# A DLRM tower on one core: pair products copied a tile at a time, and a tenth table looked up on TensorE

## What was changed

A tenth table (feature 4, 1,250 rows) is looked up on TensorE for tiles 2 and 3 instead of being gathered. The products of tiles 0 to 2 are signalled once a tile, when both halves are there, and copied from two banks at once, two of the four partition blocks by ScalarE and two by VectorE. Tile 3 is done in parts of 48 and 80 samples, one sample a matmul where there were two, and layer 1's dense part follows both. Feature 6 is transposed in a group of its own. Fill-in matmuls go from nine to seven, and some copies on ScalarE and VectorE change places.

```diff
-HOT_FEATURES = [25, 24, 14, 11, 7, 3, 2, 0, 1]
-HOT_FROM = [0, 0, 0, 0, 0, 0, 1, 1, 1]
+HOT_FEATURES = [25, 24, 14, 11, 7, 3, 2, 0, 1, 4]
+HOT_FROM = [0, 0, 0, 0, 0, 0, 1, 1, 1, 2]
...
-    ON_SCALAR = [[range(3), range(2)]] + [[range(2), range(2)]] * (NT - 1)
-    BUSY = 9
+    PARTS = [[(0, GPT)]] * (NT - 1) + [[(0, 12), (12, GPT)]]
+    BUSY = 7
...
-    SLOTS = [[21, 22, 23, DENSE], [17, 18, 19, 20], [12, 13, 15, 16], [8, 9, 10], [4, 5, 6], [0, 1, 2]]
+    SLOTS = [[21, 22, 23, DENSE], [17, 18, 19, 20], [12, 13, 15, 16], [8, 9, 10], [4, 5], [6], [0, 1, 2]]
...
+        in_two = [grams_all[:, i:i + 2].rearrange("p b g x -> p (b g) x") for i in (0, 2)]
+        IN_BANKS = [[in_two[0]], [in_two[1]], [in_two[0]], [gram[2], in_two[0]]]
...
+        def block_of(t, part, s, rows):
+            first, end = PARTS[t][part]
+            return IN_BANKS[t][part][QUAD * s:QUAD * s + rows, 0:end - first, 0:F]
+
+        def samples(t, part, s):
+            first, end = PARTS[t][part]
+            at = t * P + s * GPT
+            return slice(at + first, at + end)
...
@@ scalar, pairs_out
-                act.wait_ge(gram_done, t * NG + g + 1)
-                for s in ON_SCALAR[t][g]:
+                act.wait_ge(gram_done, PARTS_BY[t] + g + 1)
+                for s in range(0, 2):
...
@@ scalar, its list (tiles 0 to 3)
-            pairs_out(0, 0)
             slots_out(1, 0)
             hot_out(6)
-            pairs_out(0, 1)
+            split_high(8)
+            pairs_out(0, 0)
             slots_out(1, 1)
-            split_high(8)
             hot_out(7)
+            split_high(9)
             slots_out(1, 2)
             h1_out(0)
             hot_out(8)
             slots_out(1, 3)
             slots_out(1, 4)
+            slots_out(1, 5)
+
+            slots_out(2, 0)
             pairs_out(1, 0)
-            slots_out(2, 0)
-            pairs_out(1, 1)
+            hot_out(9)
             slots_out(2, 1)
...
@@ vector, its list
-            pairs_out(0, 0)
...
             nc.vector.tensor_tensor(w1_sum[:], w1_dense[:, 0], w1_dense[:, 1], ALU.add).then_inc(wsum_set, 1)
-            pairs_out(0, 1)
+            pairs_out(0, 0)
             one_hots(8)
             split_low(8)
             lone_product_of(1)
             dense_of(1)
+            one_hots(9)
+            split_low(9)
             h1_out(0)
+            h2_out(0)
             pairs_out(1, 0)
-            h2_out(0)
-            pairs_out(1, 1)
...
@@ tensor, grams
-                if t == NT - 1:
-                    for i in range(GPB):
-                        for half in range(2):
-                            b = samples(t, g, 2 * half).start + 2 * i
-                            two = slice(b, b + 2)
-                            last = nc.tensor.matmul(two_banks[g][P // 2 * half:P // 2 * (half + 1), i, 0:2 * F],
-                                                    vecT[:, two, :].rearrange("p b s -> p (b s)"),
-                                                    vecT[:, two, 0:F], start=True, stop=True)
+                part = g if len(PARTS[t]) > 1 else 0
+                first, end = PARTS[t][part]
+                if len(PARTS[t]) == 1:
+                    first, end = g * GPB, (g + 1) * GPB
+                for i in range(first, end):
+                    for s in range(SPG):
+                        b = samples(t, part, s).start - PARTS[t][part][0] + i
+                        last = nc.tensor.matmul(IN_BANKS[t][part][QUAD * s:QUAD * (s + 1), i - PARTS[t][part][0], 0:F],
+                                                vecT[:, b, :], vecT[:, b, 0:F], start=True, stop=True)
+                if end == PARTS[t][part][1]:
                     last.then_inc(gram_done, 1)
...
@@ tensor, its list
             look_up(8)
             transposes(1, 3)
             transposes(1, 4)
+            transposes(1, 5)
             layer1_pairs(0, 1)
...
             grams(1, 1)
             transposes(2, 1)
+            look_up(9)
             layer1_dense(1)
             layer3(0)
             transposes(2, 2)
             layer1_pairs(1, 0)
             transposes(2, 3)
             transposes(2, 4)
+            transposes(2, 5)
             layer1_pairs(1, 1)
...
             transposes(3, 4)
             layer3(2)
+            transposes(3, 5)
 
             grams(3, 0)
+            grams(3, 1)
             layer1_dense(3)
-            grams(3, 1)
             busy(BUSY, tp[0][:, 0])
             layer1_pairs(3, 0)
             layer1_pairs(3, 1)
```

More of the change, by code:

```diff
@@ L58, in dlrm_tower @@
     BANKS = 4
-    BANK_OF = [[0, 1], [2, 3], [0, 1]]
     NR = QUAD - NV
@@ L82, in dlrm_tower @@
     HS = HP // 16 * 16
-    HOT_BANK = [0, 1, 2, 3, 2, 3, 2, 3, 0]
-    HOT_PAIRS = [0, 0, 0, 0, 0, 0, 0, 0, 1]
+    HOT_BANK = [0, 1, 2, 3, 2, 3, 2, 3, 0, 1]
+    HOT_PAIRS = [0, 0, 0, 0, 0, 0, 0, 0, 1, 1]
     LOADS = 4
@@ L89, in dlrm_tower @@
     PAUSE = 1
-    ON_SCALAR = [[range(3), range(2)]] + [[range(2), range(2)]] * (NT - 1)
-    ON_SCALAR_BY = [len(s) for of_tile in ON_SCALAR for s in of_tile]
-    BUSY = 9
+    PARTS = [[(0, GPT)]] * (NT - 1) + [[(0, 12), (12, GPT)]]
+    PARTS_BY = [sum(len(of_tile) for of_tile in PARTS[:t]) for t in range(NT + 1)]
+    BUSY = 7
     ONES_BY = [sum(HCS[:k]) for k in range(NH + 1)]
@@ L108, in dlrm_tower @@
     GROUPS_BY = [sum(GROUPS[:t]) for t in range(NT + 1)]
-    LONE_GROUP = [5, 3, 3, 3]
+    LONE_GROUP = [6, 3, 3, 3]
     assert all(len(slots_of(t, q)) < 4 for t, q in enumerate(LONE_GROUP)) and set(LONE) <= set(SLOTS[0] + SLOTS[1])
-    AFTER = [[0], [1], [2], [3], [4, 5], []]
+    AFTER = [[0], [1], [2], [3, 4], [5, 6], []]
     assert len(AFTER) == NF and sum(AFTER, []) == list(range(GROUPS[0]))
@@ L192, in dlrm_tower @@
         gram = [grams_all[:, i] for i in range(BANKS)]
-        two_banks = [grams_all[:, 2 * g:2 * g + 2].rearrange("p b g x -> p (b g x)")
-                     .rearrange("p (g x) -> p g x", x=2 * PITCH) for g in range(NG)]
+        in_two = [grams_all[:, i:i + 2].rearrange("p b g x -> p (b g) x") for i in (0, 2)]
+        IN_BANKS = [[in_two[0]], [in_two[1]], [in_two[0]], [gram[2], in_two[0]]]
         mlp = [ps(f"mlp{i}", [P, 4, P]) for i in range(2)]
@@ L356, in free_bank @@
         def free_bank(t, g):
-            return gram[BANK_OF[t][g]].rearrange("p g x -> p (g x)")
+            return gram[2 * (t % 2) + g].rearrange("p g x -> p (g x)")
         def h2_psum(t, n):
@@ L369, in lone_psum, with copy_extra, copy_columns @@
             return tp[(GROUPS_BY[t] + LONE_GROUP[t]) % 2][0:1, 3]
-        def block_of(t, g, s, rows):
-            if t == NT - 1:
[L374 to L383, removed]
-            chunks = NC if j == 0 else NX - NC
[L386 to L392, removed]
+        def block_of(t, part, s, rows):
[5 more added lines that the diff above has]
+            return slice(at + first, at + end)
+        def copy_extra(copy, t, part, s, j):
+            chunks = NC if j == 0 else NX - NC
+            return copy(pairs[QUAD * j:QUAD * (j + 1), 0:chunks, samples(t, part, s)],
+                        block_of(t, part, s, QUAD)[:, :, NK + NC * j:NK + NC * j + chunks].rearrange("p g c -> p c g"))
+        def copy_columns(copy, t, part, s, j):
+            return copy(pairs[QUAD * j:QUAD * j + NV, :, samples(t, part, s)],
+                        block_of(t, part, s, NV)[:, :, j:NK:SPG].rearrange("p g c -> p c g"))
         @block.scalar
@@ L446, in pairs_out @@
                     if j == 1:
-                        act.wait_ge(extra_act, 2 * sum(ON_SCALAR_BY[:t * NG + g + 1]))
-                    for s in ON_SCALAR[t][g]:
+                        act.wait_ge(extra_act, 4 * (PARTS_BY[t] + g + 1))
+                    for s in range(0, 2):
                         last = copy_columns(nc.scalar.copy, t, g, s, j)
@@ L482, in _ @@
             relative(8)
+            relative(9)
             split_high(7)
-            pairs_out(0, 0)
             slots_out(1, 0)
             hot_out(6)
-            pairs_out(0, 1)
+            split_high(8)
+            pairs_out(0, 0)
             slots_out(1, 1)
-            split_high(8)
             hot_out(7)
+            split_high(9)
             slots_out(1, 2)
@@ L505, in _ @@
             slots_out(2, 4)
+            slots_out(2, 5)
+            slots_out(3, 0)
             pairs_out(2, 0)
-            slots_out(3, 0)
-            pairs_out(2, 1)
             slots_out(3, 1)
@@ L514, in _ @@
             slots_out(3, 4)
-            for g in range(NG):
-                pairs_out(3, g)
+            slots_out(3, 5)
+            pairs_out(3, 0)
+            pairs_out(3, 1)
             h1_out(3)
@@ L571, in pairs_out @@
             def pairs_out(t, g):
-                dve.wait_ge(gram_done, t * NG + g + 1)
-                for s in range(len(ON_SCALAR[t][g]), SPG):
+                dve.wait_ge(gram_done, PARTS_BY[t] + g + 1)
+                for s in range(2, SPG):
                     for j in range(2):
@@ L577, in pairs_out @@
                     if j == 1:
```

(26 more changed lines are left out.)

## The program it belongs to

```python
e = jnp.stack([tbl_f[ids[:, f]] for f in range(26)], axis=1)   # 512 x 26 x 128
sd = jnp.einsum('bfd,bd->bf', e, dense_features)
ss = jnp.einsum('bfd,bgd->bfg', e, e)
pairs = ss[:, iu, ju]                        # iu, ju = triu_indices(26, k=1): 325 pairs
h = jnp.concatenate([dense_features, sd, pairs, dense_features], axis=1)
h = jnp.maximum(h @ W_top1 + b_top1, 0.0)    # 607 -> 512
h = jnp.maximum(h @ W_top2 + b_top2, 0.0)    # 512 -> 256
y = h @ W_top3                               # 256 -> 1
```

## The kernel as it stood

| | |
|---|---|
| median of 3 runs | 118.72 us (118.66 to 120.17) |
| profiled execution, its own time / its span | 118.85 us / 116.6 us |
| busy: PE, DVE, ACT, POOL | 103.4, 75.6, 73.4, 72.4 us |
| GpSimd, one gather and the gap behind it | 0.94 and 0.30 us |
| waits in 60 to 104 us: layer 1 (L743) for pair copies on DVE | 0.9 us, once |
| chain: Gram products of tile 3 (L705), with layer 1's dense part (L730, 1.09 us) between the halves | 98.98 to 104.11 us |
| chain: DVE's twelve copies after them, then layer 1 | 104.13, 107.25 us |
| granted TensorE clock | full in all slices |

### Its profile

The page is one execution under the profiler, slowest core; times in us unless marked ns, Lnnn a source line. Parts: engine busy times, 40 slices in busy tenths (PEclk is TensorE's granted clock), DMA queues, the critical chain, the costliest instruction groups (busy, mean ns, idle before and its releaser), DMA issues.

```text
span 116.6 us, 3542 instructions
## 1 busy us (share of the span) xinstructions
PE 103.4 (89%) x1436; PEld 85.5 (73%) x1436; DVE 75.6 (65%) x203; ACT 73.4 (63%) x182; POOL 72.4 (62%) x80
## 2 busy tenths in 40 slices
PE   4498999999988969599999999699996998996992
PEld 4154768778666659399978898589885986996990
DVE  3399999999999999999970176801489112487011
ACT  5983079998855735999937079953499614386111
POOL 3777777777777777867777777777777760000000
PEclk9999999999999999999999999999999999999999
DMA  2999989693476999322202212112222110000000
GB/s 67 287 250 235 240 200 243 149 236 83 109 210 158 216 227 237 79 51 60 56 24 63 55 45 68 51 49 63 55 55 65 48 45 23 6 8 0 0 0 1
DMA packets 6078, 12.00 MB, mean 103 GB/s; under 512 B 2525, under 2 KB 3041, under 8 KB 6046
## 3 DMA queue, kind: packets, MB, share of 16 engines
q1 hardware_dynamic: 3772, 7.10, 24.8%
q0 software_dynamic: 2272, 4.66, 16.4%
q10 hardware_dynamic: 18, 0.02, 0.1%
HBM read 11.62 MB, written 0.00 MB: 100 GB/s over the span
## 4 chain that ended last, share of the span: by engine, by line
DVE 44%; PE 34%; issue 12%; ACT 3%; POOL 2%; DMA 2%; ACTq 1%; DVEq 0%
DVE one_hot L545 30%; PE mlp L743 14%; DVE pairs L391 5%; PE gram L713 5%; DVE hot_part L554 4%; PE gram L705 3%; PE tp L654 3%; DVE pairs L386 2%; POOL emb L336 2%; DMA emb<-in_tbl,ids_sb 2%; ACT w_pair L471 2%; PE gram L685 2%; PE mlp L758 2%; PE tp L758 2%; PE gram L758 2%
## 5 line engine op out<-in xcount | busy, mean ns | idle before, releaser
L336 POOL DMA_INDIRECT emb<-in_tbl,ids_sb x71 | 71.4, 1006 | 22.5 <-issue 21.0
L685 PE MATMUL gram<-one_hot,hot_part 125*128 125x512 f32 (+1 forms) x152 | 38.8, 408 | 0.8 <-DVE hot_part L554 0.8
L545 DVE TENSOR_SCALAR one_hot<-hot_rel 125x512 fp32r<-125x512 f16 (+1 forms) x76 | 34.3, 451 | 4.1 <-ACT hot_rel L403 1.8
L685 PEld LDWEIGHTS gram<-one_hot,hot_part 125*128 125x128 f32 x152 | 28.9, 200 | 8.4 <-DVE hot_part L554 1.9
L431 ACT COPY vecT<-tp 128x384 f32<-128x384 f32 (+3 forms) x29 | 20.3, 787 | 1.5 <-PE tp L654 1.3
L743 PE MATMUL mlp<-pairs,w_pair 128*128 128x128 f32 x160 | 19.1, 276 | 1.9 <-DVE pairs L391 1.9
L743 PEld LDWEIGHTS mlp<-pairs,w_pair 128*128 128x128 f32 x160 | 18.3, 192 | 2.3 <-issue 2.2
L415 ACT CAST hot_part<-hot_tab 125x1024 fp32r<-125x1024 f32 (+2 forms) x9 | 9.4, 1049 | 11.7 <-PE gram L685 7.9
L391 ACT COPY pairs<-gram 27x80 f32<-27x80 f32 x68 | 14.7, 216 | 0.9
L391 DVE COPY pairs<-gram 27x80 f32<-27x80 f32 x60 | 14.5, 241 | 0.9
L713 PE MATMUL gram<-vecT 128*32 128x26 f32 x768 | 11.1, 194 | 3.0 <-issue 1.3
(11 more groups left out here) (49 smaller groups left out, 67.4 us busy)
## 6 DMA issues: line engine op xcount, KB each, us to landing
hot_tab<-in_tbl SPq DMA_DIRECT2D x7, 448.0 KB
emb<-in_tbl,ids_sb POOLq DMA_INDIRECT x71, 3.1
hot_tab<-in_tbl SPq DMA_DIRECT2D x2, 560.0 KB
w_dense<-in_W_top SPq DMA_DIRECT2D x2, 256.0 KB
w<-in_W_top SPq DMA_DIRECT2D x1, 512.0 KB
hot_tab<-in_tbl SPq DMA_DIRECT2D x7, 52.0 KB
dense<-in_r_dense_features SPq DMA_DIRECT2D x1, 256.0 KB, 7.9
hot_tab<-in_tbl SPq DMA_DIRECT2D x2, 65.0 KB
```

Source lines behind the costliest of these rows:

```text
L336: nc.gpsimd.indirect_dma_start(emb[:, t % 2, COLD.index(f), :], None, tables[f], bass.IndirectOffsetOnAxis(ids_sb[:, t, f:f + 1], 0)).then ...
L545: nc.vector.tensor_scalar(one_hot_of(k, c), hot_rel[:, k % RELS, 0:wide(k)], float(c), None, ALU.is_equal).then_inc(one_hot_set, 1)
L685: last = nc.tensor.matmul(hot_psum(k), hot_part[:, k % 2, part, c, :], one_hot_of(k, c), start=(part, c) == steps[0], stop=(part, c) == st ...
```

## Forecast, written ahead of the run

VectorE was to set the pace until about 60 us, then nearly saturated TensorE to 99, then a serial end. Terms 2.1 + 1.3 + 1.0 + 0.7 + 0.8 - 1.0 - 0.8 gave +4.1, 122.8 us; forecast 122.2, range 119.2 to 124.3.

## Measured

The edit cost 4.7% of the run time.

The changed kernel took 125.11 us (median, 124.22 to 126.13) beside 119.03 us for the kernel before: 1.0469 times as long, 95% interval 1.036 to 1.0578. The profiled execution took 124.22 us with a span of 122.4 us, 5.8 us over the span before.

A forecast was written before the change was run, and what follows sets the result against it.

The forecast's parts named there:

- the forecast's +4.1 us: Whole kernel: the summed gains and losses, giving 122.8 us; the forecast was set at 122.2 because other engines may hide stalls.
- TensorE is nearly saturated, so the look-up is paid: TensorE, 60 to 99 us: twenty look-up steps take 3.1 us; less two transposes and a 0.9 us wait, +2.1 us.
- The sixth group stalls TensorE for a copy: Feature 6's transpose waits for a PSUM buffer before layer 1's second half, +1.3 and +1.0 us; bare in tile 3, +0.7.
- The gather wait that vanishes gives back 1.0 us, the longer copies take 0.5: Earlier gathers remove a 1.0 us TensorE wait; in tile 2, whole-tile copies starting after all products add about 0.5 us.
- Tile 0 loses 0.3 us, and VectorE sets the pace until about 60 us: Early stage: VectorE's one-hot matrices and product copies set the pace; whole-tile copies add 0.3 us of waiting in tile 0.
- The end gets 0.8 us shorter: Tile 3's serial end: layer 1's dense part (1.09 us) moves behind the products, against slightly longer copies, -0.8 us.

## Looking back

### Why the forecast had the direction right and the size wrong

The forecast was 122.2 us (119.2 to 124.3); measured were 125.11 us, 4.7% slower than before.

**Main cause.** The change puts work and waits on TensorE, which was already busy for 36 of the 39 us from 60 to 99 us, and it lengthens holes in which TensorE waits for nothing that the profile shows. Between the two traces, the tenth table's steps (2.5 us, less a wait that they fill) set TensorE back 1.7 us on the way to tile 1's layer 1. Feature 6, now a transpose group of its own (the sixth), adds waits of 0.70 and 0.78 us ahead of layer 1's second halves of tiles 0 and 1, and 0.9 us ahead of tile 3's products. The hole in tile 0's Gram products grew from 1.28 to 3.04 us, and behind it the granted clock stood at 0.57 from 50 to 54 us, so the eighth look-up took 4.67 us instead of 3.72. Runs agree that no single part carries it. Whole-tile copies alone cost 1.2%. With the tenth table added the kernel was 3.4% slower than before, with the transpose group of one vector instead 4.9%, and with tile 3's parts (48 and 80 samples, one sample a matmul) instead 6.0%. The full change, with all of them, cost 4.7%. So the costs do not add. The traces suggest why: part of each is a hole, sometimes with a fall of the clock behind it, and one part of the change can move or remove the hole of another.

Step by step between the two traces, the forecast's +4.1 us became +5.8: tile 0 cost 0.9 us more than forecast, the gather and copies of tile 2 cost 0.9 more, and the end gained 0.7 less, while the look-up and the sixth group cost 0.4 less each. The first three are the steps that failed.

**"TensorE is nearly saturated, so the look-up is paid": right.** But its steps were mis-sized. I drew a line between 112 ns for 128 columns and 203 ns for 384, and got 157 ns for 256; the twenty steps ran from 73.84 to 76.32 us, 124 ns each. The 203 ns came from a run of ten whose last step was counted to its end; by the start of what follows, twenty steps of 384 columns took 3.57 us, 179 ns each. TensorE also stood 0.50 us for ScalarE's copy of the looked-up vectors, which the forecast did not have. The term of +2.1 us measured +1.7. Leaving the tenth table out of the changed kernel gained nothing (125.00 us): layer 1 of tile 1 then waited 1.47 us for the whole-tile copies, which the look-up had filled, and more holes appeared.

**"The sixth group stalls TensorE for a copy": right.** Forecast were +1.3 and +1.0 us ahead of layer 1's second halves and +0.7 us ahead of tile 3's products; the steps measured +1.0, +0.7 and +0.9. With feature 6 back in its old group the changed kernel took 123.28 us, 1.8 us less, with intervals that overlap.

**"The gather wait that vanishes gives back 1.0 us, the longer copies take 0.5": wrong.** In tile 2 the wait of 1.00 us for a gather was replaced by one of 1.44 us for the copies, and the step came out at +0.4 instead of -0.5 us. The duration of a copy was right (324 ns against 325 forecast), so the copies of tile 2 took 3.85 us after the last product. I had counted the gather's wait as a gain although the copies end later than the gather did: of two waits at one point only the later counts. By the forecast's own numbers the copies would end at 90.8 us, gather or no gather; without this double count its sum would have been +5.1 us.

**"Tile 0 loses 0.3 us, and VectorE sets the pace until about 60 us": wrong, and the largest miss.** This stage lost 1.2 us. Before, its chain ran over VectorE, and TensorE's hole of 1.28 us lay beside it. After, the chain up to 60 us ran over TensorE, through the hole of 3.04 us and a look-up at the low clock. I took the hole for fixed and gave neither a term. Holding the tenth table's load back until after tile 0's products shortened the hole from 3.04 to 1.93 us and brought the ratio from 1.047 to 1.034, though these intervals overlap. With whole-tile copies and the sixth group but no tenth table it was 2.18 us and the clock fell as well; there the products ahead of it began 0.65 us earlier (41.02 instead of 41.67 us) than with whole-tile copies alone. So the load is one part of the hole. The earlier start of the products is likely another, but no run changed it alone. How much of the 1.2 us is the clock's also stays open: that kernel took 124.26 us in an execution at a mean granted clock of 1.00, and 123.52 to 124.97 us in three at a lower one.

**"The end gets 0.8 us shorter": wrong.** From tile 3's first product to its layer 1 it took 8.34 us before and 8.26 after. The dense part did move out of the way, but a hole of 2.04 us opened in the middle of the single-sample matmuls. With tile 3 as before there was no hole and the same stretch took 8.35 us. With the parts on whole-tile copies alone there were two holes, 2.09 and 2.73 us, and the clock stood at 0.60 from 106 to 110 us and at 0.55 from 110 to 114; that kernel took 125.40 us, 5.5 us more than without the parts, and 3.8 us of this arose in that stretch.

**What the holes are.** Those of 0.3 us or more come only in runs of short Gram matmuls, and where two follow in an unbroken run they end 128 matmul records and as many weight loads apart, in two different kernels. Ahead of each lies a packet of the DMA queue that the profile calls "instruction". In the changed kernel one started between 47.00 and 47.25 us, with work resuming at 49.82, and one between 106.75 and 107.00, with work resuming at 109.23. In the first of these windows it shared the DMA engines with the loads of queue q1 (packets, MB, share of 16 engines, which can pass 100% in so short a window):

```profile
q1 hardware_dynamic: 65, 0.07, 104.2%
q8 instruction: 1, 0.02, 28.5%
```

In the second it was alone:

```profile
q8 instruction: 1, 0.02, 23.3%
```

This holds in all ten traces: each of the twenty holes of 0.3 us or more ended 1.3 to 1.9 us after such a packet had landed. In tile 0 the packet took 1.1 to 1.3 us in every kernel, but it started at 47.2 to 48.0 us in the four that loaded the tenth table early and at 45.6 to 46.3 us in the other six. So the load delays the start of the packet, not its transfer.

The likely reading is that TensorE had used up its instructions. Two of these packets never started less than 3.4 us apart, while 128 of the short matmuls passed in 1.28 us. With whole-tile copies and the parts, the two holes of tile 3 end at 105.58 and 109.58 us, 4.0 us apart. With two samples a matmul, tile 3 has half as many instructions, and its packets (100.94 and 105.04 us with whole-tile copies alone) made no hole. The Trainium skill, "Runtime: NRT & Kernel Launch", section "Instruction fetch mechanics", says that instructions come by DMA in blocks of 16 KiB, 256 instructions, and that this is mostly hidden. The traces agree with the block (0.20 MB in 12 packets; 256 instructions between holes), but in these holes it is not hidden: 0.4 to 2.7 us a time in tile 3. That TensorE waited for exactly these packets is inferred from time and spacing; no row names them as a releaser.

### What to carry to other kernels

Before adding work to a busy engine to relieve another, take the waits that it really removes, point by point, and at each point subtract the next-latest wait. Splitting matmuls into more, shorter ones costs instructions even when the array time is the same: look for "issue" holes in long runs of short matmuls. Slower work between such runs might help; no run here tried it with the short matmuls kept. A small hole in the profile before is no constant, and one that lies beside the chain can come onto it; ask what it waits for and what the change loads at that moment, and whether the clock holds behind it.

### What the runs showed of the hardware

- Runs of 128 small matmuls with their weight loads passed in 1.28 us, while packets of the instruction queue started no less than 3.4 us apart. In two kernels such a run stood before and behind it: for 2.09 and 2.73 us, and for 0.36 and 2.45 us.
- In tile 0 the hole ended at 48.7 to 49.3 us in the six kernels without the tenth table or with its load held back, and at 49.8 to 50.6 us in the four that loaded it early. It was 1.28 us long where the products before it had begun at 41.56 us, and 2.18 us where they had begun at 41.02, with nearly the same end (49.24 and 49.02 us).
- The granted clock fell to its lower level behind holes of 1.93, 2.18, 2.45, 2.67, 3.04, 3.34 and 3.36 us in tile 0, and not behind 1.28, 1.29 and 1.98 us. In tile 3 it did not fall behind holes of 2.04 and 2.45 us in two kernels, and did behind 2.29, 2.38 and a pair of 2.09 and 2.73 us in three others, so the length of the hole alone does not decide it.
- Counted from start to start, a step of 128 columns in layer 1 passed in 112 ns, a look-up step of 256 columns in 124 ns and one of 384 in 179 ns: no straight line.
- VectorE's copy from PSUM took 220 ns for 60 elements a partition, 241 for 80, 261 for 100 and 324 for 160, close to a straight line.
